# Weight loads issued inside normalization, normalization on three engines, transformer layers unrolled, first experts summed transposed in PSUM

## The edit

Normalization takes a function that SyncE runs in the same block, so that the loads of the stage are issued there; its 16 tiles are divided over three engines, and the copies of the transposed banks over two. Weights that were gathered in pieces are laid out on the host as they lie in SBUF. The transformer's loop is unrolled, its tables are fetched one normalization ahead and scaled by GpSimd and VectorE, and the copy of k goes from VectorE to ScalarE. The first experts take a new function: the loop is unrolled, the hidden units are multiplied by the token weights on GpSimd, the down projection has the weights as the stationary operand and adds up all experts in four PSUM banks, transposed, and the banks are turned back at the end. The second experts keep the old function.

```diff
+    BY = {"dve": [0, 1, 4, 5, 8, 9, 12, 13], "act": [2, 3, 6, 10, 14, 15], "pool": [7, 11]}
...
     with nc.Block() as block:
+        if on_sync is not None:
+            block.sync(on_sync)
...
-            for t in range(NT):
+            for t in BY["dve"]:
                 nc.vector.tensor_scalar(dst[:, t, :], src[:, t, :], moments[:, t, 0:1], rstd[:, t:t + 1],
-                                        ALU.subtract, ALU.mult).then_inc(normed, 1)
+                                        ALU.subtract, ALU.mult).then_inc(normed["dve"], 1)
...
+            for t in BY["act"]:
+                nc.scalar.activation(dst[:, t, :], src[:, t, :], ACT.Identity, scale=rstd[:, t:t + 1], bias=shift[:, t:t + 1]).then_inc(normed["act"], 1)
...
-        layernorm(nc, K, X, R)
-        layernorm(nc, K, R, xhat)
+        layernorm(nc, K, X, R, on_sync=load_weights)
+        layernorm(nc, K, R, xhat, on_sync=load_rows)
...
+        @block.gpsimd
+        def _(pool):
+            pool.wait_ge(tables_loaded, 16 * 8)
+            scale_table(nc.gpsimd, 1)
...
-        with nc.Fori(0, DEPTH) as l:
+        layernorm(nc, K, X, Y, on_sync=load_tables(0))
+        for l in range(DEPTH):
...
+                    nc.scalar.copy(kT[:, :, (t - 2) * P:(t - 1) * P], psT[:, 1, :].rearrange("p (j n) -> p j n", n=P)).then_inc(S["k_copied"], 1)
...
-                    nc.vector.tensor_copy(kT[:, :, (t - 2) * P:(t - 1) * P], psT[:, 1, :].rearrange("p (j n) -> p j n", n=P)).then_inc(S["k_copied"], 1)
...
-        expert_mlps(nc, X, K, xT, cw, E, 3, F, weights)
+        summed_experts(nc, X, K, xT, cw, E, F, weights)
```

More of the change, by code:

```diff
@@ L60, in scoped, with run @@
 def scoped(f):
-    def run(nc, *args):
+    def run(nc, *args, **more):
         with sublayer(nc) as sp:
-            f(nc, sp, *args)
+            f(nc, sp, *args, **more)
     return run
@@ L89, in layernorm, with move @@
     rstd_ready = sp.sem("ln_rstd_ready")
-    normed = sp.sem("ln_normed")
+    shift_ready = sp.sem("ln_shift_ready")
+    normed = {eng: sp.sem(f"ln_normed_by_{eng}") for eng in ("dve", "act", "pool")}
     turned_ready = sp.sem("ln_turned_ready")
+    BY = {"dve": [0, 1, 4, 5, 8, 9, 12, 13], "act": [2, 3, 6, 10, 14, 15], "pool": [7, 11]}
+    def move(copy, b, eng):
+        eng.wait_ge(turned_ready, b + 1)
+        copy(dstT[:, b * BANK:(b + 1) * BANK], turned[:, b, :])
     with nc.Block() as block:
+        if on_sync is not None:
+            block.sync(on_sync)
         @block.vector
@@ L111, in _ @@
             nc.scalar.activation(std[:, :], moments[:, :, 1], ACT.Sqrt, bias=K.eps[:, 0:1]).then_inc(std_ready, 1)
[L112 to L118, removed]
+            act.wait_ge(shift_ready, 1)
+            for t in BY["act"]:
+                nc.scalar.activation(dst[:, t, :], src[:, t, :], ACT.Identity, scale=rstd[:, t:t + 1], bias=shift[:, t:t + 1]).then_inc(normed["act"], 1)
+            if dstT is not None:
+                for b in (0, 2):
+                    if scale is None:
+                        move(nc.scalar.copy, b, act)
+                    else:
+                        move(lambda o, i: nc.scalar.activation(o, i, ACT.Identity, scale=scale, bias=bias), b, act)
         @block.tensor
@@ L122, in _ @@
             for b in range(NB if dstT is not None else 0):
-                pe.wait_ge(normed, (b + 1) * TPB)
+                for eng, tiles in BY.items():
+                    need = sum(t < (b + 1) * TPB for t in tiles)
+                    if need:
+                        pe.wait_ge(normed[eng], need)
                 for j in range(TPB):
@@ L225, in l0_attention, with load_weights, load, load_rows @@
         loaded = sp.sem("weights_loaded")
[L226 to L239, removed]
-        layernorm(nc, K, X, R)
-        layernorm(nc, K, R, xhat)
+        def load_weights(sync):
+            def load(dst, src):
+                sync.dma_start(dst, src).then_inc(loaded, 16)
+            for dst, name in ((wq, "L0_attn_W_Q"), (wk, "L0_attn_W_K"), (wv, "L0_attn_W_V")):
+                load(dst[:, :], W[name])
+            load(wo[:, :, :], W["L0_attn_W_O"])
+            load(bq[:, :], W["L0_attn_b_Q"])
+            load(bk[:, :], W["L0_attn_b_K"])
+            load(bvT[:, :], W["b_V_rows"])
+        def load_rows(sync):
+            def load(dst, src):
+                sync.dma_start(dst, src).then_inc(loaded, 16)
+            load(bv[:, :], W["L0_attn_b_V"].rearrange("h k -> (h k)").partition_broadcast(P))
+            for j, name in enumerate(("L0_attn_b_O", "L0_attn_ln2_w", "L0_attn_ln2_b", "L0_attn_ln1_w", "L0_attn_ln1_b")):
+                load(rows[:, j, :], W[name].partition_broadcast(P))
+        layernorm(nc, K, X, R, on_sync=load_weights)
+        layernorm(nc, K, R, xhat, on_sync=load_rows)
         loads_done(nc, loaded, 13)
@@ L1410, in load_experts, with load_weights @@
     loaded = sp.sem("experts_loaded")
[L1411 to L1421, removed]
+    def load_weights(sync):
+        for i, w in enumerate(up_drams):
+            sync.dma_start(w1_all[:, i, :].rearrange("d (e f) -> d e f", e=E), w.rearrange("e d f -> d e f")).then_inc(loaded, 16)
+        sync.dma_start(w2_all[:, :, :, :], down_dram).then_inc(loaded, 16)
+        if b1_dram is not None:
+            sync.dma_start(b1[:, :, :], b1_dram).then_inc(loaded, 16)
+    return load_weights, (w1_all, w2_all, b1, loaded, len(up_drams) + 1 + (b1_dram is not None))
 @scoped
@@ L1536, in l1_experts, with load @@
         cw = sp.sb("expert_weights", [P, NT, E])
-        weights = load_experts(nc, sp, E, F, [W["L1_ffn_Wg"], W["L1_ffn_Wu"]], W["L1_ffn_Wd"])
-        layernorm(nc, K, X, xn, xT)
-        route_top2(nc, K, xT, W["L1_ffn_Wr"], None, E, cw)
-        expert_mlps(nc, X, K, xT, cw, E, 3, F, weights)
+        load_weights, weights = load_experts(nc, sp, E, F, [W["L1_ffn_Wg"], W["L1_ffn_Wu"]], W["L1_ffn_Wd"])
+        load_router, router = router_weights(sp, E, W["L1_ffn_Wr"], None)
+        def load(sync):
+            load_router(sync)
+            load_weights(sync)
+        layernorm(nc, K, X, xn, xT, on_sync=load)
+        route_top2(nc, K, xT, router, E, cw)
+        summed_experts(nc, X, K, xT, cw, E, F, weights)
 def l3_experts(nc, X, K, W):
@@ L1549, in l3_experts, with load @@
         cw = sp.sb("expert_weights", [P, NT, E])
-        weights = load_experts(nc, sp, E, F, [W["L3_ffn_W1"]], W["L3_ffn_W2"], W["L3_ffn_b1"])
-        layernorm(nc, K, X, xn, xT)
-        route_top2(nc, K, xT, W["L3_ffn_W_router"], W["L3_ffn_b_router"], E, cw)
+        load_weights, weights = load_experts(nc, sp, E, F, [W["L3_ffn_W1"]], W["L3_ffn_W2"], W["L3_ffn_b1"])
+        load_router, router = router_weights(sp, E, W["L3_ffn_W_router"], W["L3_ffn_b_router"])
+        b2 = sp.sb("b2", [P, D])
+        b2_loaded = sp.sem("b2_loaded")
+        def load(sync):
+            load_router(sync)
+            load_weights(sync)
+            sync.dma_start(b2[:, :], W["L3_ffn_b2"]).then_inc(b2_loaded, 16)
+        layernorm(nc, K, X, xn, xT, on_sync=load)
+        route_top2(nc, K, xT, router, E, cw)
         expert_mlps(nc, X, K, xT, cw, E, 4, F, weights)
@@ L1828, in transpose_shifted, with scale_table, _ @@
     with nc.Block() as block:
+        block.sync(on_sync)
+        def scale_table(eng, i):
+            table = tab[:, i, :, :, :]
+            eng.tensor_tensor(table, table, bcast(scl[:, i, :, :].unsqueeze(1), [P, NT, 2, 64]), ALU.mult)
+        @block.gpsimd
+        def _(pool):
+            pool.wait_ge(tables_loaded, 16 * 8)
+            scale_table(nc.gpsimd, 1)
         @block.tensor
@@ L1865, in _, with load_tables, load @@
                 nc.gpsimd.tensor_copy(shifts[:, 1, 0:1], K.ident[:, P - 1:P])
-        layernorm(nc, K, X, Y)
-        with nc.Fori(0, DEPTH) as l:
+        w = sp.sb("wqkv", [P, 3 * 512])
+        tab = sp.sb("rope_tables", [P, 2, NT, 2, 64])
+        scl = sp.sb("qk_scales", [P, 2, 2, 64])
+        tables_loaded = [sp.sem(f"tables_loaded_{l}") for l in range(DEPTH)]
+        def load_tables(l):
+            def load(sync):
+                sync.dma_start(tab[:, :, :, :, :], W["xpos"]).then_inc(tables_loaded[l], 16)
+                for i, name in enumerate(("L2_ffn_q_scale", "L2_ffn_k_scale")):
+                    src = W[name][l, :]
+                    sync.dma_start(scl[:, 0, i, :], src.partition_broadcast(P)).then_inc(tables_loaded[l], 16)
+                    sync.dma_start(scl[:, 1, i, 0:32], src[32:64].partition_broadcast(P)).then_inc(tables_loaded[l], 16)
+                    sync.dma_start(scl[:, 1, i, 32:64], src[0:32].partition_broadcast(P)).then_inc(tables_loaded[l], 16)
+                sync.dma_start(w[:, :], W["L2_ffn_wqkv"][l, :, :]).then_inc(tables_loaded[l], 16)
+            return load
+        layernorm(nc, K, X, Y, on_sync=load_tables(0))
+        for l in range(DEPTH):
             with sublayer(nc) as inner:
@@ new lines, in _ @@
+            for t in range(NT):
+                dve.wait_ge(S["sq_ready"], t + 1)
+                if t >= 2:
```

(51 more changed lines are left out.)

360 lines of the change are left out of this document (245 added, 115 removed).

## The program it belongs to

```python
def _layernorm(x, axis=-1, eps=1e-05):
    m = jnp.mean(x, axis=axis, keepdims=True)
    v = jnp.var(x, axis=axis, keepdims=True)
    return (x - m) / jnp.sqrt(v + eps)

def _L1_ffn_ref(x, Wr, Wg, Wu, Wd):            # E = 9 experts, I = 352
    ...                                        # cw: top-2 weight of each token and expert
    gate = jax.nn.silu(jnp.einsum('th,ehi->tei', xf, Wg))
    hidden = gate * jnp.einsum('th,ehi->tei', xf, Wu)
    out = jnp.einsum('tei,eih,te->th', hidden, Wd, cw)

def _layer(x, wqkv, qs, ksc, wo, ...):         # _L2_ffn_ref, two such layers
    h = shift_token(x)
    q, k, v = jnp.split(h @ wqkv, 3, axis=-1)
    q = l2norm(q) * qs
    k = l2norm(k) * ksc
    q, k = rotary_xpos(q, k)
    ...                                        # local attention, then a GEGLU block with its own normalization
```

## Baseline

| what | value |
|---|---|
| time, median of 3 runs (lowest, highest) | 4102.65 us (4097.87, 4115.72) |
| the profiled execution: time, span in the profile | 4107.34 us, 4105.6 us |
| TensorE matmul busy | 3337.6 us (81%) |
| VectorE busy | 2507.4 us (61%) |
| ScalarE busy | 1721.8 us (42%) |
| GpSimd busy | 1492.1 us (36%) |
| loads (hardware queue) | 27.78 MB, 2.4% of 16 DMA engines |
| granted clock, mean | 0.902 |
| first expert stage: first load issued, first load of the next stage | 2079.90, 2460.49 |
| the same for the transformer | 2844.67, 3455.10 |

### Its profile

How to read it: one execution, slowest core, us unless ns; L and a number is a source line. 1 busy time by engine, 2 the same in 40 slices (tenths; PEclk the granted TensorE clock), 3 DMA queues, 4 the chain that set the end, 5 groups by cost and what they waited for, 6 DMA issues and landing times. The chain is left out here.

```text
span 4105.6 us, 52345 instructions
## 1 busy us (share of the span) xinstructions
PE 3337.6 (81%) x19328; PEld 1887.2 (46%) x19328; DVE 2507.4 (61%) x4334; ACT 1721.8 (42%) x2964; POOL 1492.1 (36%) x1144
## 2 busy tenths in 40 slices
PE   3899999999959789499969985665696686895798
PEld 2233333333323689432235543554373474354466
DVE  6676767676545889642135557997774764765211
ACT  0233333323325667488922227772462562112232
POOL 1355555655733778142100003442531530451000
PEclk9999999999979999799979997887898897966899
DMA  1000000000000000000010000000001000000100
GB/s 40 1 1 1 1 1 1 1 1 1 1 24 0 1 2 1 2 4 1 1 48 0 0 1 15 1 1 30 3 1 36 3 7 4 6 1 3 42 0 11
DMA packets 37493, 30.96 MB, mean 8 GB/s; under 512 B 15738, under 2 KB 33988, under 8 KB 36804
## 3 DMA queue, kind: packets, MB, share of 16 engines
q1 hardware_dynamic: 37252, 27.78, 2.4%
HBM read 26.00 MB, written 1.05 MB: 7 GB/s over the span
## 5 line engine op out<-in xcount | busy, mean ns | idle before, releaser
L478 ACT ACTIVATE prob<-ring 128x1024 f32<-128x1024 f32 (+1 forms) x320 | 286.7, 896 | 657.8 <-PE ring L384 657.8
L532 POOL TENSOR_TENSOR prob<-prob 128x1024 f32<-128x1024 f32 (+3 forms) x240 | 467.7, 1949 | 261.0 <-PE outs L400 155.8
L595 DVE TENSOR_REDUCE bank_max<-ring 128x2 f32<-128x1024 f32 (+1 forms) x320 | 337.3, 1062 | 123.5 <-PE ring L441 117.4
L381 PE MATMUL ring<-q,k 64*128 64x512 f32 (+3 forms) x1280 | 316.5, 572 | 7.8 <-DMA neg_max_rows<-neg_max_partsT 5.3
L400 PE MATMUL outs<-prob,v 128*64 128x512 f32 (+3 forms) x1280 | 305.6, 556 | 3.4 <-POOL prob L538 2.7
L1311 ACT ACTIVATE prob<-scores 128x1024 f32<-128x1024 f32 (+3 forms) x320 | 264.9, 899 | 40.6 <-PE scores L1253 37.6
L1013 PE MATMUL weights<-diag_rz,picked 128*128 128x128 f32 x2048 | 242.1, 279 | 39.4 <-ACT diag_rz L923 23.5
L1468 PE MATMUL gate<-xT,w_experts 128*128 128x512 f32 (+1 forms) x472 | 242.8, 622 | 35.3 <-POOL w_experts L1457 21.0
L895 POOL TENSOR_TENSOR all_sums<-sim_tile 128x1024 f32<-128x1024 f32 x128 | 247.9, 1967 | 60.6 <-DVE picked L979 36.0
L1670 PE MATMUL y<-wo,prod 128*128 128x128 f32 x1024 | 171.0, 345 | 111.0 <-DVE prod L1770 111.0
L1013 PEld LDWEIGHTS weights<-diag_rz,picked 128*128 128x128 f32 x2048 | 236.2, 195 | 44.2 <-ACT diag_rz L923 23.9
(11 more groups left out here) (440 smaller groups left out, 7118.6 us busy)
## 6 DMA issues: line engine op xcount, KB each, us to landing
rope_tables<-const_xpos SPq DMA_DIRECT2D x2, 2048.0 KB
w_all<-in_L_ffn_W SPq DMA_DIRECT2D x1, 2048.0 KB, 8.3
w_all<-in_L_ffn_W SPq DMA_DIRECT2D x4, 512.0 KB, 9.3
w_all<-in_L_ffn_Wg SPq DMA_DIRECT2D x1, 1584.0 KB, 7.1
w_all<-in_L_ffn_Wu SPq DMA_DIRECT2D x1, 1584.0 KB, 11.1
wqkv<-in_L_ffn_wqkv SPq DMA_DIRECT2D x2, 768.0 KB
w_all<-in_L_ffn_Wd SPq DMA_DIRECT2D x2, 576.0 KB, 12.1
wq<-in_L_ffn_w_q SPq DMA_DIRECT2D x1, 1024.0 KB, 7.9
```

The source lines that it names most:

```text
L381: nc.tensor.matmul(ps[:, h * BANK:h * BANK + w], k32[r, p % 2, k * P:(k + 1) * P], q32[r, p % 2, cols], start=True, stop=False)
L478: nc.scalar.activation(prob[:, n % PROBS, :].rearrange(two, h=2)[:, :, 0:w], ring(("qk", n)).rearrange(two, h=2)[:, :, 0:w], ACT.Exp).then ...
L532: nc.gpsimd.tensor_tensor(to, to, prob[:, n % PROBS, :].rearrange(two, h=2)[:, :, 0:w], ALU.add).then_inc(S["summed"], 1)
L595: nc.vector.tensor_reduce(bmax[:, :, t, j], both[:, :, 0:w], axis=AX_X, op=ALU.max).then_inc(S["dve_used"], 1)
```

## Measured

Change in run time: -2.7%.

| what | before | after |
|---|---|---|
| time, median of 4 runs each on one chip (lowest, highest) | 4108.27 us (4097.87, 4115.72) | 3994.51 us (3986.37, 4002.57) |
| the profiled execution: time, span | 4107.34, 4105.6 us | 3997.12, 3995.3 us |
| granted clock, mean | 0.902 | 0.908 |

The change is faster: 0.973 of the time before, with an interval of 0.971 to 0.975, some 114 us. The predicted time was 3982 us, its range 3930 to 4030.

A forecast was written before the change was run, and what follows sets the result against it. TensorE was taken to bound the experts, VectorE to be busiest in the transformer. Savings of 58 + 25 + 20 + 10 + 8 = 121 us gave 3982 us, range 3930 to 4030 us.

The forecast's parts named there:

- Load-only blocks: Blocks that only issue loads: three at 12 us and five at 4 to 5 vanish inside normalization, saving 58 us.
- Waits for data inside blocks: Waits inside working blocks for rotary tables in both transformer layers and for seven smaller loads go, saving 25 us.
- seven smaller loads: Waits inside blocks for seven smaller loads, estimated at 2 to 4 us each, go.
- The step on the tables: Each transformer layer: the wait of 3.65 us for the rotary tables goes, twice.
- Normalization: Half the 16 tiles leave VectorE for ScalarE and GpSimd: 4.19 us becomes 2.3, eleven calls save 20 us.
- Experts: First experts: TensorE bounds them, 36 groups stay at about 8.5 us; only the loop's boundaries go, saving 10 us.
- The 0.5 us that the third chunk was to wait: Experts' groups: the ring of two slots makes the third chunk wait for VectorE's second, put at 0.5 us.
- Transformer: Transformer layers: VectorE, the busiest engine there, loses part of the 4.5 us table scaling and the copy of k: 8 us.
- The counter-case: Experts: every chunk waits for the one before, 12 us a group, 126 us more, 4108 us; slower overall given 0.03.

## Looking back

### Why the prediction came near, and which of its steps missed

The main cause of the 114 us is the loads. In the kernel before, eight blocks held nothing but SyncE's issuing of weight loads, 58 us in all, and every other engine stood at their barriers. The change issues them beside the statistics of normalization, and lays the weights out so that one transfer takes 2.91 us to issue where three took 10.73. With the loads put back into blocks of their own the kernel took 4033.6 us, 39 more than the changed one's 3994.5; with the old layouts as well, 4064.5 us, 70 more. (That kernel has thirteen such blocks, as it also sets apart the small loads which the kernel before issued in working blocks; by their rows they last some 64 us, 41 with the new layouts and 24 more of issue time with the old, so the 70 is a little more than the kernel before lost.) With all else taken back, and only loads, layouts, unrolled layers and tables left as changed, the kernel was still 87 us faster than before. The rule of the Trainium skill, "DMA: Bandwidth & Descriptors", section "Rules for kernel authors", to issue a transfer early, compute, and wait for it late, agrees with some 23 us of waits for smaller loads that are gone from the trace; the 39 us are the issuing itself.

Point by point, as the prediction put it:

- *Load-only blocks, 58 us.* Right: the prediction had read two of the eight blocks and estimated the others, and those that vanished add up to 58 in the trace. With the loads alone and in the old layouts the kernel took 67 to 70 us more. The reason given was incomplete: 12 us of issuing do not fit behind the 9 us of other work that it named. It left out the new layouts, which cut the first experts' issue to 4.3 us.
- *Waits for data inside blocks, 25 us: twice 3.65 for the rotary tables, the rest for seven smaller loads.* The step on the tables failed. The smaller loads gave some 23, more than the 18 put for them. At the tables 5.3 us were lost where 7.3 were to be won. Before, VectorE scaled them beside the first projections, and the waits were 3.65 us in the first layer and 2.69 in the second. The change put the scaling into a block that has to end before the projections start. In the first layer its products also waited there 6.0 us for the load of the projections' weights, issued last and awaited together with the tables, and GpSimd's took 6.59 us beside VectorE's 2.29. From the transposition to the first sums the first layer went from 14.15 to 19.93 us, the second from 13.62 to 13.17. With the loads put back into blocks of their own the first layer's stretch took 12.93 us: the products no longer waited, and GpSimd's took 4.52. The term measured some 18.
- *Normalization, 20 us.* This step failed. It counted VectorE's tiles, 4.19 us to 2.14, at every call. Of twelve calls (not eleven) eight are followed by transposes, and there the chain runs through the first four tiles, which take 1.1 to 1.2 us on either division, and TensorE's 16 transposes, 3.65 us now and 4.19 before; a call won 0.3 us. The four others won 1.5 to 1.8. That is 9 us by the traces; with the old normalization the kernel took 3997.0 us, 2.5 more, and compared by ratios 5 less, so the total does not show even that.
- *Experts: the group stays at about 8.5 us, 10 us for the loop's boundaries.* Near in both numbers: 8.38 us, and 11.7 for the function; with the old function put back its stage lasted 11.1 us longer. The 11.7 is a balance, though. In the trace of the kernel before, the two boundaries between turns of the loop cost 9.0 and 7.3 us, and the shorter groups give some 4 more; the start and the end of the new function, where the last groups also turn the banks back and take 10.2 us each, take some 9 of it back. The 0.5 us that the third chunk was to wait is not there, as TensorE's rows follow each other without a gap.
- *Transformer, 8 us.* Too small by half: the tile loops got 15.6 us shorter, and with the copy of k put back on VectorE the kernel took 4015.5 us, 21 more (16 by ratios). VectorE was busy for 70.3 of the loop's 80.3 us, and the copy cost it 10.2 us a layer and 4.3 of waiting for TensorE. The prediction named VectorE as the busiest engine and gave the 8 us to the copy and the table scaling together. The scaling gave nothing, as it had ended 1.7 us before the first squares were ready; the copy alone, twice 10.2 us of an engine that sets the pace, had to be priced from its rows. ScalarE had the room: 35.3 us busy in that loop.
- *The counter-case, 12 us a group and 4108 us.* The chunks overlap: 8.38 us a group. It did not happen.

So the sum of 121 us came near the 114 by luck, because its misses went both ways: normalization 11 us and the tables 13 too much; the transformer's loop 8, the small loads 5 and the experts 2 too little, and the load of X, 2 us, left out. That makes 114 us by the traces, but the spans of the profiled executions differ by 110. The convolution of the fourth mixer, which the change does not touch, took 9.5 us longer: TensorE waited 12.3 us for GpSimd there, where it had waited 2.8. Small differences elsewhere go the other way.

What stays open: the kernels that were run account for 67 to 70 us by loads and layouts and 23 to 27 by work moved; the remaining 17 to 24, fetching router, attention and projection weights early, the load of X and the unrolled layers, were not taken back by themselves. The old layouts with the loads issued inside normalization were not run either. With the old layouts the first experts' loads take some 12 us to issue, the normalization lasts 11.4, so the layouts may add little once the issue is hidden; the 31 us hold for loads in blocks of their own. Scaling the tables on VectorE alone was not tried.

### What to carry to other kernels

Look in the timeline for blocks in which only the queue of loads works: their length is pure loss. Issuing from a block that computes hides it, and a layout that lets one transfer replace several shortens it. Let work that waits for loads wait only for those that it reads, and do not move it out of a block in which it was hidden: the scaling of the tables lost 5.8 us in one layer by both. Moving work to an idle engine pays where the engine that loses it is busy for nearly all of a loop (the copy of k, 16 to 21 us for two layers), and pays nothing where another engine's chain ends the block anyway (normalization ahead of transposes, 0.3 us a call). Where totals scatter by 8 us, compare a change of 10 us in its own stage; and where a stage moved that nothing had touched, look for the wait in it that grew.

### What the runs showed of the hardware

GpSimd and VectorE hold each other up on the same kind of product. The timeline of the kernel after, the tables of layer 1 (GpSimd, VectorE), then of layer 2:

```profile
2795.15 6.59 POOL L2092 TENSOR_TENSOR rope_tables<-rope_tables,qk_scales 128x2048 f32<-128x2048 f32 x1 [7.45 <-DMA wqkv<-in_L_ffn_wqkv]
```
```profile
2795.10 2.29 DVE L2092 TENSOR_TENSOR rope_tables<-rope_tables,qk_scales 128x2048 f32<-128x2048 f32 x1 [1.73 <-DMA wqkv<-in_L_ffn_wqkv]
```
```profile
3067.10 4.52 POOL L2092 TENSOR_TENSOR rope_tables<-rope_tables,qk_scales 128x2048 f32<-128x2048 f32 x1 [41.96 <-POOLq L57]
```
```profile
3070.59 3.18 DVE L2092 TENSOR_TENSOR rope_tables<-rope_tables,qk_scales 128x2048 f32<-128x2048 f32 x1
```

Where VectorE began 0.05 us ahead it took 2.29 us and GpSimd 6.59; where GpSimd was at it already, GpSimd took 4.52 and VectorE 3.18. The 2.07 us more on GpSimd are nearly VectorE's whole 2.29, and VectorE's 0.89 nearly the 1.03 that GpSimd still had to go. The Trainium skill, "SBUF — State Buffer", section "SBUF: two separate sides", calls the ports that these two share an exclusive lock, which whichever starts first keeps for its whole instruction. The trace agrees, by 6.59 against 4.52 us. In the kernel with only loads, layouts and unrolled layers left, GpSimd began 1.18 us ahead and took 4.50 us, and VectorE 5.46.

The same held up a stage that nothing had touched, the convolution of the fourth mixer. There GpSimd makes 16 diagonals, each a product of 128x128, before TensorE may start; soon VectorE begins a row of products of 128x2048, 2.35 us each. GpSimd in the kernel before, then TensorE's convolution there; GpSimd in the kernel after up to 3387.8 and from 3389 on, then VectorE and TensorE:

```profile
3487.46 4.18 POOL L2462 TENSOR_SCALAR tap_diagonals<-ident,conv_w 128x128 f32<-128x128 f32 x12 [2.07 <-DMA conv_b<-in_L_attn_conv_b]
```
```profile
3500.27 9.98 PE L2451 MATMUL conv<-padded,tap_diagonals 128*128 128x512 f32 x19 [2.80 <-POOL tap_diagonals L2462]
```
```profile
3385.04 2.82 POOL L2731 TENSOR_SCALAR tap_diagonals<-ident,conv_w 128x128 f32<-128x128 f32 x8 [3.34 <-DMA conv_b<-in_L_attn_conv_b]
...
3389.15 19.13 POOL L2731 TENSOR_SCALAR tap_diagonals<-ident,conv_w 128x128 f32<-128x128 f32 x8
```
```profile
3388.97 7.13 DVE L2762 SCALAR_TENSOR_TENSOR acc<-padded,conv_w,acc 128x2048 f32<-128x2048 f32 x3
```
```profile
3406.03 4.45 PE L2720 MATMUL conv<-padded,tap_diagonals 128*128 128x512 f32 x6 [12.26 <-POOL tap_diagonals L2731]
```

Until VectorE begins, a diagonal takes 0.37 us; beside VectorE's products it takes 2.41, one to each of them. In the kernel before, 12 were done ahead of VectorE. In the kernel after, the loads of this block landed 1.3 us later, only 8 were done, and the others made the convolution start 9.5 us later, 24.55 us after the loads' issue instead of 15.08. The kernels of the experiments had 7, 8 or 11 done, and TensorE started 27, 24.5 and 17.4 us after the issue; from there to the next block it was 75.2 to 76.0 us in all eight. Why the loads landed later stays open.

TensorE's granted clock moved another stage that nothing had touched. Ten us of the second attention (stretch, its length, busy time of each engine, granted clock), in the kernel after and in the one with the old normalization at the same place of the program, about 1 us later:

```profile
1745.00:1750.00 5.00, 4.70 (x42) 1.50 (x38) 2.50 (x2) 4.00 (x8) 4.37 (x7) 1.00 0.01 3
1750.00:1755.00 5.00, 4.70 (x38) 1.61 (x38) 2.98 (x4) 4.23 (x7) 4.33 (x7) 1.00 0.01 2
```
```profile
1746.00:1751.00 5.00, 5.00 (x27) 1.55 (x26) 0.47 (x1) 3.45 (x4) 2.29 (x4) 0.50 0.00 0
1751.00:1756.00 5.00, 5.00 (x26) 1.18 (x24) 2.77 (x2) 1.75 (x4) 2.41 (x4) 0.67 0.02 3
```

The one has the full 2.4 GHz, the other starts at 1.2 and does 53 matmuls where the first does 80. In both TensorE had paused some 10 us earlier, busy for 1.1 us of 2 in the one and for 0.3 of 2 in the other, and the clock had fallen; it stayed at the lower level for some 7 us in the one and for some 17 in the other. What follows in that stage stands some 5 us later, though the normalization ahead of it had differed by 0.3 us at most. Such shifts of 5 to 10 us, by the clock and by the wait for GpSimd, are why the totals of the kernels with the old normalization and the old experts say less than their stages.
